# Expert rows that carry residual, moments, probability and token number, gathered and scattered by index on one core

## What was changed

A row is now 260 elements: the residual of 256, its mean, its 1/deviation, its probability, and its token number. The router scatters that row, not the normalized one. The expert phase gathers a tile twice by a list of row numbers (once to normalize on VectorE and multiply, once for the residual), joins on VectorE, and GpSimd scatters the joined rows in token order, into `x1` after the first phase and into the output after the second. `slots_out`, `finish`, Griffin's gathers and joins, and the zeroing of tails are gone; all of `slots_in` is filled with zeros during Mamba instead (rows past the end of an expert repeat its last one). Griffin loads `x1` by plain transfers. Its weights are loaded three pieces per expert tile and scaled by ScalarE; its softplus is computed in the Mamba phase; its semaphores are set during the expert phase. The first loads of the kernel are issued one block earlier.

```diff
-ROOM = NT + 1
+ROOM = NT
+MEAN, RSTD, PROB, ID = D, D + 1, D + 2, D + 3
+ROW = D + 4
+PIECES = 3
...
@@ start_loop_sems
                 def _(e, n=n):
+                    if n < 2:
+                        first_loads[n](e)
                     for s in loop_sems[n::4]:
                         e.sem_inc(s, START)
@@ router_stage
+    def pool_scatter(g, s, q=0):
+        wait_apart(g, passed_g, rstd_done, after(s + 1))
+        if not direct:
+            wait_apart(g, passed_g, noted, after(s + 1))
         wait_apart(g, passed_g, step_done, at(s, NR))
         for t in range(2):
-            g.indirect_dma_start(slots_in[:, :], bass.IndirectOffsetOnAxis(pos_i[:, t:t + 1], 0), rows(s)[:, t, :],
-                                 None).then_inc(scattered, 16)
+            g.indirect_dma_start(slots_in[:, :], bass.IndirectOffsetOnAxis(pos_i[:, t:t + 1], 0),
+                                 whole(s, q)[:, t, :], None).then_inc(scattered, 16)
@@ group_stage
+        step(v.tensor_tensor(past_last[:, :, 0:E - 1], past[:, :, 0:E - 1], gap[:, 0:E - 1].unsqueeze(1).to_broadcast([P, MAXT, E - 1]), ALU.mult))
+        step(v.tensor_reduce(stop, past_last[:, :, 0:E - 1], AX.X, ALU.add))
...
+        step(v.tensor_tensor(row, skip, tile, ALU.add))
+        step(v.tensor_scalar(row, row, float(P), c["part"][:, :], ALU.mult, ALU.add))
+        step(v.tensor_scalar(stop, stop, until[:, 0:1], None, ALU.add))
+        step(v.tensor_tensor(rows[:, :], row, stop, ALU.min))
...
-    def fill_tails(q, first):
...
@@ mamba_phase, sync
                 for g in range(6, NT):
                     sp_csb(sp, g)
+                    if g - 5 < NS:
+                        fill_slots(sp, g - 5)
...
-                fill_tails(sp, 0)
@@ moe_phase
-        def sp_load(sp, s):
-            sp.wait_ge(xT_ps, after(s))
-            row = sp.value_load(rows[0:1, bass.ds(s, 1)], min_val=0, max_val=E * ROOM - 1)
-            sp.dma_start(xin[:, :], slots_in[bass.ds(row * P, P), :]).then_inc(xin_loaded, 16)
...
-            between()
-
-        def act_down(act, s):
-            act.wait_ge(y_ps, after(s + 1))
-            act.wait_ge(y_stored, after(s * 16))
-            act.activation(yout[:, :], b[4][:, 0:D], ACT.Copy).then_inc(y_done, 1)
-            wait_apart(act, waits_passed_a, y_done, after(s + 1))
-            act.dma_start(slots_out[bass.ds(s * P, P), :], yout[:, :]).then_inc(y_stored, 16)
+            if isinstance(s, int) and 0 <= s - (NT - len(scales)) < len(scales):
+                scales[s - (NT - len(scales))](act)
+
+        def dve_x(v, s):
+            v.wait_ge(xin_loaded, s * 16 + 16)
+            v.wait_ge(xT_ps, after(s))
+            v.tensor_scalar(xs[:, :], xin[:, 0:D], xin[:, MEAN:MEAN + 1], xin[:, RSTD:RSTD + 1], ALU.subtract,
+                            ALU.mult).then_inc(xs_done, 1)
+            dve_pick(v, s + 1)
...
         def dve_up(v, s, between=lambda: None):
+            dve_x(v, s + 1)
             v.wait_ge(sg_done, after(s + 1))
-            v.wait_ge(gu_ps, after(2 * s + 2))
+            v.wait_ge(gu_ps, after(s * 2 + 2))
             v.wait_ge(hT_ps, after(s))
             v.tensor_tensor(h[:, :], sg[:, :], b[2][:, :], ALU.mult).then_inc(h_done, 1)
+            between()
             v.wait_ge(hT_ps, after(s + 1))
+            v.wait_ge(y_ps, after(s))
             v.tensor_copy(hT[:, :, :].rearrange("p k t -> p (k t)"), b[3][:, :]).then_inc(hT_done, 1)
+
+        def dve_down(v, s):
+
+            v.wait_ge(y_ps, after(s + 1))
+            v.wait_ge(xres_loaded, s * 16 + 16)
+            if not isinstance(s, int) or s:
+                v.wait_ge(y_stored, s * 16)
+            v.tensor_copy(token[:, :], xres[:, ID:ID + 1]).then_inc(y_done, 1)
+            dve_pick_again(v, s + 1)
+            v.scalar_tensor_tensor(out=yout[:, :], in0=b[4][:, 0:D], scalar=xres[:, PROB:PROB + 1], in1=xres[:, 0:D],
+                                   op0=ALU.mult, op1=ALU.add).then_inc(y_done, 1)
+
+        def pool_load(g, s):
+            g.wait_ge(xs_done, after(s))
+            wait_apart(g, waits_passed_g, picked, after(s + 1))
+            g.indirect_dma_start(xin[:, :], None, slots_in[:, :], bass.IndirectOffsetOnAxis(rows_now[0][:, 0:1], 0)).then_inc(
+                xin_loaded, 16)
+
+        def pool_load_again(g, s):
+            g.wait_ge(y_done, after(s * 2))
+            wait_apart(g, waits_passed_g, picked_again, after(s + 1))
+            g.indirect_dma_start(xres[:, :], None, slots_in[:, :], bass.IndirectOffsetOnAxis(rows_now[1][:, 0:1], 0)).then_inc(
+                xres_loaded, 16)
+
+        def pool_store(g, s):
+            wait_apart(g, waits_passed_g, y_done, after(s * 2 + 2))
+            g.indirect_dma_start(dst, bass.IndirectOffsetOnAxis(token[:, 0:1], 0), yout[:, :], None).then_inc(y_stored, 16)
+
+        def pool_tile(g, s):
+            pool_load(g, s + 2)
+            if isinstance(s, int) and not s:
+                return
+            pool_load_again(g, s)
+            pool_store(g, s - 1)
...
+                for s in range(early):
+                    pool_tile(g, s)
+                    for piece in prepare[s * PIECES:(s + 1) * PIECES]:
+                        piece(g)
+                with g.Fori(early, load_count(g)) as s:
+                    pool_tile(g, s)
@@ griffin_phase
         def dve_stats(v, s, q):
-            dve_join(v, s, q)
-            dve_rows(v, s + 1, 1 - q)
+            if isinstance(s, int) and s < 3:
+                for n in range(s, s + 1 if s < 2 else NS):
+                    v.wait_ge(r["x1_in"][n], 16)
...
-        def dve_x(v, s):
+        def dve_x(v, s, q):
             v.wait_ge(S["down_ps"], after(s + 1))
             v.wait_ge(S["xadd_done"], after(s + 1))
+            v.wait_ge(R["scattered_seen"], after(s - 1))
...
         def pool_body(g, s, q, ahead, behind):
             pool_s2(g, s)
+            if behind and not (isinstance(s, int) and s < 2):
+                R4(g, s - 2, q)
...
             if ahead > 1:
-                pool_gather(g, s + 3, 1 - q)
+                g.wait_ge(S["xn_done"], at(s + 2, 2))
                 pool_biases(g, s + 2, q)
             if behind:
-                R2(g, s - 1)
-                R3(g, s - 1)
-                R4(g, s - 1)
+                R2(g, s - 1, 1 - q)
+                R3(g, s - 1, 1 - q)
+                R["pool_scatter"](g, s - 1, 1 - q)
@@ build
+        def fill_slots(sp, k):
+            sp.wait_ge(zeros_made, 1)
+            if k:
+                sp.wait_ge(slots_filled, 32 * k)
+            rooms = slots_in.rearrange("(e t p) d -> p e t d", e=E, p=P)
+            for t in range(2):
+                sp.dma_start(rooms[:, :, 2 * k + t, :], zeros[:, :].unsqueeze(1).to_broadcast([P, E, ROW])).then_inc(slots_filled, 16)
...
-def finish(m, x, r, slots_out, out):
...
```

More of the change, by code:

```diff
@@ L99, in start_loop_sems, with reserve @@
                 on(_)
+    def reserve(self, names):
+        self.reserved = {n: self.loop_sem(n) for n in names}
     def clear(self, e):
@@ L120, in make_constants @@
         "tile_no": m.sb("tile_no", [P, MAXT]),
+        "part": m.sb("part", [P, 1]),
     }
@@ L284, in dve_R2, with dve_R3 @@
         assert n[0] == HOT
[L285 to L289, removed]
+    def dve_R3(v, s, q=0):
         n = [HOT]
@@ L349, in room @@
         return ap.rearrange("p (a b) -> p a b", b=shape[1]) if len(shape) == 2 else ap
-    over, past = room(E, NT), room(MAXT, E)
-    counts, spare, last, tile, expert, skip = room(E), room(E), room(1), room(MAXT), room(MAXT), room(MAXT)
-    need, ends, table, rows, small_i, tails = (r[n] for n in "need ends table rows small_i tails".split())
+    over, past = room(E, NT), scratch[:, MAXT * E:2 * MAXT * E].rearrange("p (a b) -> p a b", b=E)
+    past_last = scratch[:, 0:MAXT * E].rearrange("p (a b) -> p a b", b=E)
+    spare, last, tile, expert, skip = small(E), small(1), small(MAXT), small(MAXT), small(MAXT)
+    counts, until, gap = small(E), small(E), small(E)
+    row, stop = small(MAXT), small(MAXT)
+    need, ends, table, rows, small_i = (r[n] for n in "need ends table rows small_i".split())
     counts_ps, group_step = m.sem(tag + "counts_ps"), m.sem(tag + "group_step")
-    NTAILS, NGROUP = 2, 14
     wide = lambda ap, k: ap.unsqueeze(2).to_broadcast([P, E, k])
@@ L390, in dve_group, with mamba_phase @@
         v.tensor_copy(small_i[:, 2:3], last[0:1, :])
-        step(v.tensor_tensor(rows[:, :], skip[0:1, :], tile[0:1, :], ALU.add))
-        step(v.tensor_scalar(small_i[:, 1:2], ends[0:1, E - 1:E], 16.0, float(START), ALU.mult, ALU.add))
-        assert n[0] == NGROUP, n[0]
-    def fill_tails(q, first):
[L397 to L405, removed]
+        step(v.tensor_scalar(small_i[:, 1:2], ends[0:1, E - 1:E], 16.0, None, ALU.mult))
+    return pe_group, dve_group
+def mamba_phase(nc, a, c, w, x, r, slots_in, x_loaded, load_router, load_expert_part, fill_slots, later_loop_sems):
     ident, tri_le, tri_gt, ones = c["ident"], c["tri_le"], c["tri_gt"], c["ones"]
```

(92 more changed lines are left out.)

436 lines of the change are left out of this document (175 added, 261 removed).

## The computation

```python
def reference(u, ...):                      # u: (1, 2048, 256)
    x = u + mamba2(layernorm(u), ...)       # 512 inner, 8 heads, state 128
    x = x + moe(layernorm(x), router_w, gate_w, up_w, down_w)
    x = x + griffin(...)                    # rmsnorm weights norm1_w, norm2_w
    x = x + moe(layernorm(x), router_w, gate_w, up_w, down_w)

def moe(h, router_w, gate_w, up_w, down_w): # 8 experts, 512 inner, top 1
    p = sigmoid(h @ router_w); e = argmax(p)
    return p[e] * (silu(h @ gate_w[e]) * (h @ up_w[e])) @ down_w[e]

def griffin_gates(x, a_param, ...):
    log_a = -8 * softplus(a_param) * sigmoid(x @ ga_W + ga_b)
    a = exp(log_a); h = scan(a, sqrt(-expm1(2 * log_a)) * (i * x))
```

## Baseline

| | |
|---|---|
| median of 3 runs | 916.29 us (916.24 to 918.37) |
| profiled execution's own time, and its span | 918.28 us, 916.4 us |
| TensorE matmul busy | 735.8 us, 80% |
| VectorE busy | 439.8 us, 48% |
| ScalarE busy | 373.4 us, 41% |
| GpSimd busy | 302.8 us, 33% |
| TensorE busy, 340 to 440 us (first expert phase) | 100.0 of 100 us, granted clock 1.00 |
| TensorE busy, 570 to 700 us (Griffin) | 122.7 of 130 us, granted clock 1.00 |
| TensorE busy, 760 to 860 us (second expert phase) | 98.2 of 100 us, granted clock 0.99 |
| TensorE busy, 900 us to the end | 0 us |

### One profiled run, no edit

One profiled execution on the slowest core, in us unless ns is written; L12 is line 12 of the kernel. 1 busy time (PEld: TensorE's weight loads), 2 busy tenths in 40 slices (PEclk: granted clock), 3 DMA queues, 4 the chain that ended last, 5 costly groups with the idle time before them and its releaser, 6 DMA issues. The chain is left out here.

```text
span 916.4 us, 12761 instructions
## 1 busy us (share of the span) xinstructions
PE 735.8 (80%) x3168; PEld 542.3 (59%) x3169; DVE 439.8 (48%) x1069; ACT 373.4 (41%) x798; POOL 302.8 (33%) x473
## 2 busy tenths in 40 slices
PE   3688899998986289999735899999998828999970
PEld 3575677676654146666424677878777714666640
DVE  3626777777853312222154667686765341222213
ACT  2466577877751112222123635564455211222210
POOL 2125455775664381000050444345521210000005
PEclk9679899999987589999957999999999968999995
DMA  6690511111110351111110000000000020111115
GB/s 188 200 362 27 187 46 59 57 37 35 46 59 17 117 150 44 46 46 46 40 29 6 12 12 13 24 11 23 22 14 13 7 69 29 42 44 46 46 46 178
DMA packets 42172, 57.14 MB, mean 62 GB/s; under 512 B 6664, under 2 KB 32784, under 8 KB 42128
## 3 DMA queue, kind: packets, MB, share of 16 engines
q1 hardware_dynamic: 25776, 35.35, 11.8%
q0 software_dynamic: 4512, 12.61, 4.6%
q10 hardware_dynamic: 11840, 8.68, 3.0%
HBM read 39.39 MB, written 17.24 MB: 62 GB/s over the span
## 5 line engine op out<-in xcount | busy, mean ns | idle before, releaser
L1432 DVE TENSOR_TENSOR f_h<-f_sg,f_b 128x512 f32<-128x512 f32 x42 | 28.9, 687 | 140.6 <-PE f_b L1391 140.6
L1628 PE MATMUL gb<-g_x1nT,g_up_W 128*128 128x256 f32 x384 | 86.5, 382 | 6.0 <-ACT g_x1nT L1728 6.0
L1391 PE MATMUL f_b<-gate,f_xT 128*128 x168 | 86.0, 636 | 3.3 <-ACT f_xT L1412 2.2
L1406 PE MATMUL f_b<-down,f_hT 128*128 x336 | 79.8, 380 | 2.5 <-DVE f_hT L1434 1.9
L1628 PEld LDWEIGHTS gb<-g_x1nT,g_up_W 128*128 128x128 f32 x384 | 71.7, 190 | 17.0 <-ACT g_x1nT L1728 5.7
L1391 PE MATMUL f_b<-up,f_xT 128*128 x168 | 80.3, 601 | 0.0
L1406 PEld LDWEIGHTS f_b<-down,f_hT 128*128 128x128 f32 x336 | 60.6, 190 | 9.7 <-issue 3.2
L933 DVE SCALAR_TENSOR_TENSOR mb<-xpre,conv_w,mb 128x256 f32<-128x256 f32 x144 | 59.8, 481 | 9.6 <-ACT mb L741 9.5
L2134 POOL DMA_INDIRECT gx<-slots_out,pos_i x16 | 15.2, 953 | 143.5 <-DMA slots_out<-f_y 138.9
L1434 DVE COPY f_hT<-f_b 128x512 f32<-128x512 f32 x42 | 29.0, 692 | 68.0 <-PE f_b L1398 68.0
L1417 ACT ACTIVATE f_sg<-f_b 128x512 f32<-128x512 f32 x42 | 25.1, 597 | 85.1 <-PE f_b L1391 85.1
(11 more groups left out here) (340 smaller groups left out, 1549.3 us busy)
## 6 DMA issues: line engine op xcount, KB each, us to landing
down<-csd SPq DMA_DIRECT2D x16, 512.0 KB, 3.9
f_xin<-slots_in SPq DMA_DIRECT2D x46, 128.0 KB, 2.0
slots_out<-f_y ACTq DMA_DIRECT2D x42, 128.0 KB, 1.7
gate<-in_L_ffn_gate_w_dram SPq DMA_DIRECT2D x1, 4096.0 KB, 14.4
up<-in_L_ffn_up_w_dram SPq DMA_DIRECT2D x1, 4096.0 KB, 15.5
slots_out<-zeros SPq DMA_DIRECT2D x1, 3200.0 KB, 14.1
down<-in_L_ffn_down_w_dram SPq DMA_DIRECT2D x1, 3072.0 KB, 15.7
x<-in_L_attn_a_u_dram ACTq DMA_DIRECT2D x4, 512.0 KB, 6.0
```

Source lines behind the costliest of these rows:

```text
L1391: last = pe.matmul(bank[:, :], xT[:, k, :], w[name][:, bass.ds(ex, 1), k, :].rearrange("p a f -> p (a f)"), start=(k == 0), stop=(k == KD ...
L1406: last = pe.matmul(b[4][:, 0:D], hT[:, k, :], w["down"][:, bass.ds(ex, 1), k, :].rearrange("p a f -> p (a f)"), start=(k == 0), stop=(k == ...
L1432: v.tensor_tensor(h[:, :], sg[:, :], b[2][:, :], ALU.mult).then_inc(h_done, 1)
L1628: last = pe.matmul(up_banks[f % 3][:, half * ST:(half + 1) * ST], w[name][:, k, f * P:(f + 1) * P], x1nT[:, k, :], start=(k == 0), stop=(k ...
```

## On the chip

Faster: a run takes 2.4% less time than it did.

The changed kernel takes 894.28 us (893.66 to 894.71, 4 runs) against 916.26 us (913.77 to 918.37) beside it: ratio 0.9761, 95% interval 0.9735 to 0.9786. The profiled execution took 894.71 us, its span is 893.0 us.

The account below looks back on a forecast made before the run. TensorE was taken to bound both expert phases and nearly all of Griffin, standing still between phases and behind the last expert tile. Sum: 916.3 - 23 - 5 - 2 - 1 + 2 + 1 = 888 us, range 877 to 902.

Parts of the forecast that it names:

- Griffin's beginning: Between first expert phase and Griffin, TensorE still for 18.5 us: plain x1 load and one semaphore round less save about 5 us.
- the first expert phase: First seven tiles: three weight loads added on the same queue, gathers behind them; 1 us more in all than today's stalls.
- The end: Behind the last expert tile: one join and one scatter left, ending some 5 us after 887.94; about 23 us less.
- Griffin itself: Griffin's steady part: loses VectorE's joins and GpSimd's gathers beside a TensorE that is 94% busy; 2 us less.
- The first loads one block earlier: Kernel's start: earlier first loads gain 1 us.
- The group stage: Some eight small steps more per layer, about 3 us together, half behind the tail zeroing that goes: 2 us more.
- The expert tile: Both expert phases: a tile takes 5.93 us, set by TensorE; GpSimd's three indirect transfers, 3.8 us, fit.
- The ring of join, residual gather, scatter and landing: Expert tiles: from one join to the next about 0.5 + 2.5 + 2 = 5 us, which just fits.
- The rival that it might not fit: Expert tiles: ring takes 6.7 us, not 5; each of 42 tiles costs 0.8 more, 921 us; chance of slower 0.05.

## Looking back

### Why the prediction was right in the main and too low by 6 us

**The main cause.** The kernel became 22 us faster because the work behind the last expert tile went: from TensorE's last product to the kernel's end it took 28.6 us before and takes 9.9 after. The old kernel with those gathers and joins left out, and with them the wait for the last stores, took 890.5 us against 918.2 beside it, and its end 2.9 us. In the two profiled executions the other gains (the time up to the first gate product 4.3, Griffin's beginning 4.8, Griffin 5.2, the shorter tile 2.0) come to 16 us and are mostly lost again: 10.2 us in the first expert phase and 1.4 ahead of the second.

**How close the forecast came is in part luck.** It had 28 us less; the spans differ by 23.4. The end gained 4.3 us less and the first expert phase lost 9.2 us more than forecast, 13.5 us together; the other terms came out 9 us better than forecast and made up two thirds of that.

**The end, forecast 23 us less, measured 18.7.** The mechanism was right, the remaining way was undercounted at 5 us. Two things were left out. The forecast let the last join begin when TensorE ends, as the last eviction had done; it begins 2.0 us later, since its result buffer waits for the landing of the scatter ahead. And the forecast let the kernel end when the last scatter lands. SyncE, which waits for that, is ready to leave the phase at 889.4 us, but GpSimd's closing instruction behind its last scatter takes 6.6 us (886.2 to 892.7), and the kernel ends at 893.0: 3.6 us more. Without these two the way is 4.4 us, near the forecast's 5. With a buffer of its own for the last tile the join still began 1.3 us late, for the residual rows, GpSimd's closing instruction again took 6.6 us, and the end took 9.2 us: both buffers are single. In the old kernel without its finish, where GpSimd had long closed, the end followed SyncE by 0.2 us (888.9 and 889.1). Why GpSimd's closing takes so long, and whether it can be hidden, no run shows.

**Griffin's beginning, forecast 5, measured 4.8.** The plain load is behind the last scatter, and the semaphores' block is gone. TensorE now stands still 13.8 us there and not 18.5.

**Griffin itself, forecast 2, measured 5.2.** The forecast counted the gathers and joins that went and gave nothing to GpSimd's new order. With GpSimd's new wait for VectorE's normalized rows alone taken out, Griffin took 259.7 us and not the 256.1 to 257.8 of five profiled kernels that have it: the order is worth 1.9 to 3.6 us. Against 263.0 before, 3.3 us are then left for the gathers, the joins and the new position of the wait for scatters, which weren't separated. Why the order helps isn't shown either; by TensorE's first transposes of each, the four supersteps in the middle take 28.9 to 29.3 us with the wait and 29.7 to 30.1 without it.

**The first loads one block earlier, forecast 1 us gained: not seen.** ScalarE issues transfers until 10.3 us inside the block, all engines leave it together, and GpSimd's constants begin at 12.28 us and not 4.53. TensorE's first work waits for them until 16.3 us; before it waited until 12.8 for the weights. With the first loads moved back behind the block, the first join of Mamba came at 82.55 us, against 83.92 to 86.10 in five profiles with the loads ahead. So at the kernel's start the step loses 1.4 to 3.6 us. What is left of that at the end isn't shown: Mamba's last join came at 293.35 us with the loads moved back, amid the 291.26 to 294.64 of those five, and the time of 892.0 us can't be told from the change's.

**The group stage, forecast 2 us lost in all, measured about 1 us gained.** From the last join of Mamba (294.61 us before, 292.53 after) to the first gate product it went from 26.7 to 24.5 us; ahead of the second expert phase it went from 22.9 to 24.3. The added steps were sized well: in the first layer VectorE's steps of this stage take 5.8 us (304.79 to 310.59) and not 4.3 (308.09 to 312.43). The forecast left out that Mamba's last router rows come sooner: they are normalized by 296.7 us, 4.2 us behind the last join, and not 5.5 (300.1). Before, GpSimd took its two steps of that normalization (from 297.75) behind two scatters (295.40 and 296.74); after, it takes them first (294.35 and 294.61). And from VectorE's last step to the first tile's transposes it takes 5.2 us and not 7.6; the wait for the tail zeroing, now gone, lay there, and its share wasn't separated. Mamba's earlier end itself, 2.1 of the 4.3 us ahead of the first gate product, isn't shown to be a gain: the old kernel without its finish, with Mamba unchanged, had its last join at 291.90 us.

**The expert tile, forecast unchanged at 5.93, measured 5.82.** The ring of join, residual gather, scatter and landing was estimated at 5 us and forecast just to fit beside TensorE, and so it does: behind the last tile but one it took 5.3 us from join to join (879.76 to 885.06), and the second phase fell by 2.0 us. The rival that it might not fit, which would have made the kernel slower, didn't come true. Why the tile is 0.1 us shorter isn't shown.

**The first expert phase, forecast 1 us lost, measured 10.2: the largest miss.** The forecast had gathers stand behind the weight loads and put 1 us on it without working it out from rows. Three things were left out or undersized: gathers stand behind up to 1.5 MB of weights, two loads of 768 KB, on GpSimd's queue (5.5 us from issue to use and not 2.9); GpSimd waits for all loads ahead of the next gather (2.98 us, one tile of 11.6 us); and in both places TensorE, having stood still for 1.1 and 3.0 us, is granted the lower clock for a while (down products of 1.89 us take 3.4 and 3.7 us; the stretches show a granted clock of 0.67 and 0.72). With the same loads issued by SyncE, the phase took 131.1 us and not 141.5, and the kernel 887.3 us. With only the wait moved five tiles on, it took 138.2 us and 889.1. The Trainium skill, page "DMA: Bandwidth & Descriptors", section "SWDGE vs HWDGE vs iDMA", says that direct and indirect transfers issued from GpSimd both go through its one software queue, while SyncE feeds other queues of the same transfer engines in turn with it. The trace agrees: behind the two big loads the gather took 5.5 us on the same queue, and with the loads on SyncE's queue the first two gathers, beside them in time, took 5.4 and 7.0 us and not 2.9 and 4.4, while the transfer engines were full. How much of the 10 us is the queue and how much GpSimd's program order was not separated; the loads left both at once.

### What to carry to other kernels

Work behind the last product counts in full: look there first, and have each tile finish its own result if the engine that does it has room beside the bottleneck. Count the way to the kernel's true end, and not only to the last landing: here GpSimd's closing instruction, behind its last indirect transfer, ended 3.3 us after SyncE had seen the landing. An engine that feeds a loop with single-buffered gathers is part of the loop: loads, and above all waits for loads, placed between its gathers cost whole stalls, so issue bulk loads on another engine's queue. They share the transfer engines even so: the first two gathers beside them took 5.4 and 7.0 us here, and not 2.9 and 4.4. Loads put ahead of a barrier hold everybody at it until they are issued.

### What the runs showed of the hardware that wasn't expected

- Issuing ten transfers on ScalarE's queue takes from 0.82 to 10.3 us; two of them hold the queue for over 2 us each (2.27 and 2.08 us), the others for 0.45 to 0.8.
- Behind its last indirect transfer of an expert phase, GpSimd's closing DRAIN took 4.5 to 6.6 us in the profiled kernels with the change, and the other engines waited for it: it ended at 892.7 us where SyncE had been ready at 889.4.
- A stall of 3 us in a phase that is otherwise full costs more than itself: the down products behind it took 3.65 us and not 1.89 at the lower clock.
- The length of the disturbed phase isn't steady: with the weight loads and the wait for them unchanged it was 141.5, 143.2, 144.9 and 146.2 us in four profiled kernels, and its longest tile 11.6, 13.9, 14.0 and 14.8 us, while the second expert phase was within 128.4 to 129.0 in every kernel with the change.
- Making GpSimd's two additions wait for a VectorE step made Griffin shorter: 256.1 to 257.8 us with the wait, 259.7 without.
